# Phase ends of a four-layer graph network: split last norms, stores by pairs, an earlier mend, later clears of semaphores, factors copied by ScalarE

## The edit

1. `give_back` and its barrier are gone. The semaphores of a finished phase are put on a list, and `clear_past` clears them in the GpSimd program of a later phase, behind its last gather; one clear and one barrier stand at the end of the kernel.
2. In the phases that normalise (`gin`, `gcn2`, `hop`), ScalarE normalises tiles 0 to 3 of the last group and VectorE tiles 4 to 7.
3. The last group of a node or hop phase is stored by pairs of tiles, four DMAs of 256 KB in place of one of 1024 KB; in `gin` SyncE issues them, where ScalarE issued the store.
4. In the first hop `wrote` is raised once the run sums have landed; before, it waited for the products' stores too.
5. The factors of a group are copied by ScalarE at tile 6 of the group before; before, VectorE copied them at the group's start.

```diff
-    def give_back():
-        nc.clear_and_free_semaphores(taken)
-        nc.all_engine_barrier(sem_only=True)
-
-    ctx.callback(give_back)
+
+    ctx.callback(past.extend, taken)
     return sem
+
+
+def clear_past(nc, past):
+    nc.clear_and_free_semaphores(past)
+    past.clear()
...
                     gather(e, rows[b][:, t, :], table[:, :], tabs["other"][:, n:n + 1]).then_inc(got[b][t // Q], 16)
 
+                clear_past(nc, c.past)
                 e.wait_ge(fix_sum, 1)
                 e.wait_ge(wrote, 1)
...
-                for k in (3, 2, 1):
+                for k in (3, 2):
...
-                for b in range(R):
-                    e.wait_ge(put[b], 16 * uses(s, b))
-                    if first_hop:
-                        e.wait_ge(put_run[b], 16 * uses(s, b))
-                e.sem_inc(wrote, 1)
+                lg, lb = NG - 1, (NG - 1) % R
+
+                def pairs(view, rows, by, landed):
+                    for t in range(0, G, Q):
+                        e.wait_ge(by, lg * G + t + Q)
+                        e.dma_start(view[:, lg * G + t:lg * G + t + Q, :], rows[:, t:t + Q, :]).then_inc(landed, 16)
+
+                def all_landed(landed):
+                    for b in range(R):
+                        e.wait_ge(landed[b], 16 * (uses(s, b) + (G // Q - 1) * (b == lb)))
+
+                if first_hop:
+                    pairs(rows_of(runs), run[lb], summed, put_run[lb])
+                    all_landed(put_run)
+                    e.sem_inc(wrote, 1)
+                pairs(rows_of(out), made[lb], kept, put[lb])
+                all_landed(put)
+                if not first_hop:
+                    e.sem_inc(wrote, 1)
...
+        def last_store(e):
+            g, b = NG - 1, (NG - 1) % R
+            if hop:
+                e.wait_ge(scored, g + 1)
+                e.dma_start(tile_rows(scores, g), head[b][:, 2, :, :]).then_inc(put_scores[b], 16)
+            order = [(t, t < SHARED) for t in range(0, G, Q)]
+            if normed_out:
+                order = [(t, mine) for k in range(0, SHARED, Q) for t, mine in ((k, True), (SHARED + k, False))]
+            for t, mine in order:
+                if mine or not normed_out:
+                    e.wait_ge(normed, g * G + t + Q)
+                else:
+                    e.wait_ge(normed_too, t + Q - SHARED)
+                e.dma_start(out[:, g * G + t:g * G + t + Q, :],
+                            O[b][:, t:t + Q, 0:D] if hop else O[b][:, t:t + Q, :]).then_inc(put[b], 16)
...
             @block.scalar
             def _(e):
+                def copy_factors(g, b):
+                    if not first(g):
+                        if kind == "gin":
+                            e.wait_ge(factors, g - R + 1)
+                        else:
+                            e.wait_ge(normed if kind == "gcn1" else summed, (g - R + 1) * G)
+                    name = {"gin": "dinv", "gcn1": "dinv2", "gcn2": "degree"}[kind]
+                    if present is not None:
+                        e.activation(factor[b][:, 2, :], cols(present, g), ACT.Copy).then_inc(factored, 1)
+                    e.activation(factor[b][:, 0, :], cols(tables[name], g), ACT.Copy).then_inc(factored, 1)
...
+                        if summed_in and t == G - 2 and not (isinstance(g, int) and g == NG - 1):
+                            copy_factors(g + 1, (b + 1) % R)
...
-                        norm(*back(NG, NG % R, t, NORM))
+                        lg, lb, lt = back(NG, NG % R, t, NORM)
+                        if lg < NG - 1 or lt < SHARED:
+                            norm(lg, lb, lt)
 
             @block.vector
             def _(e):
-                def copy_factors(g, b):
-
-                    if kind == "gcn1" and not first(g):
-                        e.wait_ge(normed, (g - R + 1) * G)
-                    name = {"gin": "dinv", "gcn1": "dinv2", "gcn2": "degree"}[kind]
-                    if present is not None:
-                        e.tensor_copy(factor[b][:, 2, :], cols(present, g))
-                    e.tensor_copy(factor[b][:, 0, :], cols(tables[name], g)).then_inc(factored, 1)
...
                 if normed_out:
-                    ask(NG - 1, (NG - 1) % R)
-                    finish(NG - 1, (NG - 1) % R)
+                    g, b = NG - 1, (NG - 1) % R
+                    ask(g, b)
+                    finish(g, b)
+                    if next_end is not None:
+                        e.tensor_copy(O[b][:, SHARED:G, D:OW],
+                                      next_end[:, g * G + SHARED:NG * G].unsqueeze(2).broadcast_to([P, G - SHARED, H]))
+                    e.wait_ge(factors, g + 1)
+                    for t in range(SHARED, G):
+                        e.tensor_scalar(O[b][:, t, 0:D], O[b][:, t, 0:D], scale[b][:, t:t + 1], shift[b][:, t:t + 1],
+                                        ALU.mult, ALU.add).then_inc(normed_too, 1)
...
         gat_phase(nc, c, x3, tiled(x3), scores, edge_src, edge_dst, w["gat"], out, spill)
+        clear_past(nc, c.past)
+        nc.all_engine_barrier(sem_only=True)
```

More of the change, by code:

```diff
@@ L35 @@
 HALF = 4
+SHARED = 4
 EPS = 1e-5
@@ L99, in tile_rows, with semaphores @@
     return view[lo:hi, g * G:(g + 1) * G, :] if isinstance(g, int) else view[lo:hi, bass.ds(g * G, G), :]
-def semaphores(nc, ctx, name):
+def semaphores(nc, ctx, name, past):
     taken = []
@@ L152, in __init__ @@
         self.nc, self.s, self.ctx = nc, s, ctx
+        self.past = []
         T = s.T
@@ L176, in constants @@
     with ExitStack() as ctx:
-        sem = semaphores(nc, ctx, "consts")
+        sem = semaphores(nc, ctx, "consts", c.past)
         num = ctx.enter_context(nc.sbuf_tensor("num", [P, s.T], I32))
@@ L407, in __init__ @@
         self.c, self.edges, self.weight, self.moved = c, edges, weight, moved
-        sem = semaphores(nc, ctx, "weights")
+        sem = semaphores(nc, ctx, "weights", c.past)
         self.word = ctx.enter_context(nc.sbuf_tensor("weights_word", [P, W], F32))
@@ L455, in __init__ @@
         T = c.s.T
-        self.sem = sem = semaphores(nc, ctx, "src")
+        self.sem = sem = semaphores(nc, ctx, "src", c.past)
         def sb(n, shape, dt):
@@ L542, in sort @@
         with ExitStack() as ctx:
-            sem = semaphores(nc, ctx, "network")
+            sem = semaphores(nc, ctx, "network", c.past)
             def sb(n, shape, dt):
@@ L632, in __init__ @@
         T = c.s.T
-        self.sem = semaphores(nc, ctx, name)
+        self.sem = semaphores(nc, ctx, name, c.past)
         def sb(n, shape, dt):
@@ L1035, in sb @@
             return ctx.enter_context(nc.sbuf_tensor(f"{name}_{n}", shape, dt))
-        sem = semaphores(nc, ctx, f"{name}")
+        sem = semaphores(nc, ctx, f"{name}", c.past)
         flag = [sb(f"flag{b}", [P, G], F32) for b in range(R)]
@@ L1493, in node_phase @@
         eps_made = sem("eps_made") if kind == "gcn2" else None
+        normed_too = sem("normed_too") if normed_out else None
         got = got_semaphores(sem)
@@ L1560, in _ @@
                 if not scalar_stores:
-                    for k in (3, 2, 1):
+                    for k in (3, 2):
                         store(e, NG - k, (NG - k) % R)
+                last_store(e)
                 for b in range(R):
-                    e.wait_ge(put[b], 16 * uses(s, b))
+                    e.wait_ge(put[b], 16 * (uses(s, b) + (G // Q - 1) * (b == (NG - 1) % R)))
                     if hop:
@@ L1612, in norm @@
                         e.wait_ge(factors, g + 1)
-                        if next_end is not None:
+                        if next_end is not None and isinstance(g, int) and g == NG - 1:
+                            e.activation(O[b][:, 0:SHARED, D:OW],
+                                         next_end[:, g * G:g * G + SHARED].unsqueeze(2).broadcast_to([P, SHARED, H]), ACT.Copy)
+                        elif next_end is not None:
                             e.activation(O[b][:, :, D:OW], cols(next_end, g).unsqueeze(2).broadcast_to([P, G, H]), ACT.Copy)
@@ L1616, in norm @@
                                  bias=shift[b][:, t:t + 1]).then_inc(normed, 1)
-                    if t == G - 1 and scalar_stores:
+                    if t == G - 1 and scalar_stores and not (isinstance(g, int) and g == NG - 1):
                         store(e, g, b)
@@ L1654, in _ @@
                     e.activation(tables["root"][:, :], tables["degree"][:, :], ACT.Sqrt).then_inc(rooted, 1)
+                    e.wait_ge(rooted, 2)
+                if summed_in:
+                    copy_factors(0, 0)
                 run_groups(e, s, body)
@@ L1680, in add @@
                         if present is not None:
-                            e.wait_ge(factored, g + 1)
+                            e.wait_ge(factored, 2 * (g + 1))
                     if not (first(g) and n < 4):
@@ L1728, in finish @@
                 def finish(g, b):
+                    if kind == "gin":
+                        e.wait_ge(factored, g + 1)
```

(6 more changed lines are left out.)

## The program it belongs to

```python
def layernorm(x):  # rows, eps 1e-5
    return (x - mean(x)) / sqrt(var(x) + eps)

# L0, gin
h = (segment_sum(x[edge_col], edge_row) + x) @ W1 + b1
out0 = h @ W2 + b2
x = layernorm(x + out0)
# L1, two gcn convolutions with self loops, relu between
def gcn_conv(x, W):
    h = x @ W
    norm = dinv[src] * dinv[dst]
    return segment_sum(h[src] * norm[:, None], dst)
x = layernorm(x + gcn_conv(relu(gcn_conv(x, W1)), W2))
# L2, two weighted hops
h1 = segment_sum(edge_val[:, None] * x[edge_col], edge_row)
h2 = segment_sum(edge_val[:, None] * h1[edge_col], edge_row)
x = layernorm(x + concat([x, h1, h2]) @ W + b)
# L3, attention with 4 heads of 64
xt = (x @ weight).reshape(-1, 4, 64)
alpha = softmax(leaky_relu((xt[row] * attn_l).sum(-1) + (xt[col] * attn_r).sum(-1), 0.01), axis=1)
tmp = einsum('nh,nhd->nd', alpha[:n], xt[col[:n]])
x = layernorm(x + broadcast_over_heads(tmp))
```

## Where the time went without the edit

| | us or share |
|---|---|
| median of 3 runs | 5850.39 (5846.28 to 5864.44) |
| profiled execution, its own time | 5854.49 |
| its span in the profile | 5852.8 |
| GpSimd busy | 4180.9 (71%) |
| VectorE busy | 4081.3 (70%) |
| TensorE matmul busy | 3756.8 (64%) |
| ScalarE busy | 3263.4 (56%) |
| mean granted TensorE clock | 0.824 of full speed |

### Its profile

One profiled execution on the slowest core, in us unless ns is written; L12 is line 12 of the kernel. 1 busy time (PEld: TensorE's weight loads), 2 busy tenths in 40 slices (PEclk: granted clock), 3 DMA queues, 4 the chain that ended last, 5 costly groups with the idle time before them and its releaser, 6 DMA issues. The chain is left out here.

```text
span 5852.8 us, 89655 instructions
## 1 busy us (share of the span) xinstructions
PE 3756.8 (64%) x17737; PEld 2746.5 (47%) x17737; DVE 4081.3 (70%) x11994; ACT 3263.4 (56%) x8400; POOL 4180.9 (71%) x4331
## 2 busy tenths in 40 slices
PE   5664499910018882001888799979989985666664
PEld 1110287710017772000666577767767774444443
DVE  9777699967753335776999766656666665766766
ACT  9783276633235553322666665556657674556555
POOL 0777677767777776777777677767767777777775
PEclk9755699965559996555999999999999997888887
DMA  0666699956668885666999799888879984545544
GB/s 5 199 210 203 204 307 306 306 190 205 209 217 305 312 307 202 203 203 238 328 347 345 279 318 317 314 298 318 316 267 319 317 310 142 164 154 156 166 154 133
DMA packets 387704, 1432.78 MB, mean 245 GB/s; under 512 B 100152, under 2 KB 157028, under 8 KB 281300
## 3 DMA queue, kind: packets, MB, share of 16 engines
q1 hardware_dynamic: 179060, 883.50, 41.8%
q0 software_dynamic: 201424, 496.26, 28.0%
q10 hardware_dynamic: 7056, 51.38, 2.2%
HBM read 881.97 MB, written 569.72 MB: 248 GB/s over the span
## 5 line engine op out<-in xcount | busy, mean ns | idle before, releaser
L137 POOL DMA_INDIRECT gcn_e_rows<-z,dst_other x784 | 761.3, 971 | 278.3 <-issue 223.6
L1310 PE MATMUL hop_e_out_ps<-w_hop,hop_e_hT 128*128 128x260 f32 x3136 | 832.1, 388 | 0.0
L1594 PE MATMUL gcn_n_out_ps<-w_gcn,gcn_n_hT 128*128 128x256 f32 x3136 | 812.8, 382 | 0.0
L1127 ACT ACTIVATE gcn_e_run<-gcn_e_run_ps 128x256 f32<-128x256 f32 x784 | 300.9, 384 | 719.3 <-DVE gcn_e_run_ps L1100 688.8
L1194 PE MATMUL gcn_e_carry<-gcn_e_run,dst_fix 128*128 128x256 f32 x4 | 2.4, 715 | 1028.7 <-ACT gcn_e_run L1127 1028.7
L137 POOL DMA_INDIRECT gin_e_rows<-in_x,src_other x392 | 383.8, 979 | 271.4 <-POOLq L113 152.3
L1310 PEld LDWEIGHTS hop_e_out_ps<-w_hop,hop_e_hT 128*128 128x128 f32 x3136 | 538.4, 192 | 64.9 <-ACT hop_e_hT L1342 8.7
L1100 DVE SCALAR_TENSOR_TENSOR gcn_e_run_ps<-gcn_e_run_ps,gcn_e_flag,gcn_e_rows 128x256 f32<-128x256 f32 x784 | 386.4, 493 | 253.1 <-DMA gcn_e_rows<-z,dst_other 216.6
L1594 PEld LDWEIGHTS gcn_n_out_ps<-w_gcn,gcn_n_hT 128*128 128x128 f32 x3136 | 538.8, 192 | 41.7
L2021 PE MATMUL gat_out_ps<-w_gat,gat_hT 128*128 128x260 f32 x1568 | 532.1, 473 | 3.8 <-ACT gat_XT L2049 3.6
L1642 ACT ACTIVATE gcn_n_hT<-gcn_n_hT_ps 128x256 f32<-128x256 f32 x784 | 301.1, 384 | 406.9 <-PE gcn_n_hT_ps L1581 398.7
(11 more groups left out here) (371 smaller groups left out, 11027.9 us busy)
## 6 DMA issues: line engine op xcount, KB each, us to landing
gcn_n_X<-z SPq DMA_DIRECT2D x98, 1024.0 KB
runs<-gcn_e_run SPq DMA_DIRECT2D x96, 1024.0 KB
x<-gcn_n_O SPq DMA_DIRECT2D x49, 1040.0 KB
hop<-hop_e_made SPq DMA_DIRECT2D x49, 1040.0 KB
hop_e_first_made<-hop SPq DMA_DIRECT2D x49, 1040.0 KB
hops<-hop_e_made SPq DMA_DIRECT2D x49, 1040.0 KB
hop_n_X<-x SPq DMA_DIRECT2D x49, 1040.0 KB
z<-gin_n_O ACTq DMA_DIRECT2D x49, 1024.0 KB
```

What stands on the lines that cost most here:

```text
L137: return e.indirect_dma_start(out=out, out_offset=None, in_=table, in_offset=bass.IndirectOffsetOnAxis(ap=index, axis=0))
L1127: e.activation(run[b][:, t, :], run_ps[t % RUNS][:, 0:D], ACT.Copy).then_inc(copied, 1)
L1310: last = e.matmul(out_ps[o][:, 0:WIDE], hT[t % RINGS][:, k, :], weight[:, k, :], start=(k == 0), stop=(k == KC - 1))
L1594: last = e.matmul(dst, hT[o][:, k, :], weight[:, k, :], start=(k == 0 and bias is None), stop=(k == KC - 1))
```

## Expected

The prediction took GpSimd's gathers to set the pace, so only each phase's end, from last gather to next first, counts. Its terms, 10 + 4 + 4 + 3 + 3 = 24 us, gave 5826 us, range 5811 to 5840 us.

## Timing with the edit

The edit hardly moved the run time (-0.33%).

The changed kernel takes 5830.98 us (median of 10 runs, 5827.32 to 5844.0), the kernel before 5851.69 us (5846.28 to 5864.44): 20.7 us less. The ratio is 0.9967, 95% interval 0.9959 to 0.9974, so it is faster. The forecast was 5826 us, from 5811 to 5840.

What follows compares the result with a forecast made beforehand.

Steps and rivals of the forecast that it cites:

- The clears, 10 us: Between phases: moving the clears behind gathers and dropping their barrier, 15 SyncE waits of 11.5 us, takes 10 us off.
- the fear that they would hold back every mend by 1 us: Counter-case: clears in GpSimd's stream delay mends about 1 us in nine phases; with new tail waits, 5850 us; within 0.3%: 0.26.
- The mend of the first hop, 4 us: First hop's end: the mend no longer waits for the product store and starts about 4 us earlier; minus 4 us.
- Pairs where tiles come 1 us apart, 4 us: Ends of second hop and first gcn phase: a quarter-size last store lands some 2 us sooner; minus 4 us.
- The three normed phases, 3 us: Ends of the normed phases: split halves eight norms of 4.02 us, but stores fill the DMA engines; 1 each, minus 3 us.
- The factors, 3 us: Two short copies per group leave VectorE: tails 0.3 us faster in three phases, perhaps slightly quicker gathers; minus 3 us, an estimate.

## Looking back

### Why the prediction was right, and the one term that was not

The main cause of the 20.7 us (5851.69 to 5830.98 us, ratio 0.9967, 0.9959 to 0.9974) is that GpSimd, whose gathers set the pace, sits idle for less time between phases: 330.1 us at ten phase starts before, 309.7 us after, in the two profiles. The largest part, 12.6 us when moved alone (interval 7.6 to 18.7), is the clears of semaphores with their barriers; the earlier mend of the first hop and the last stores and norms share the rest.

- **The clears, 10 us.** The prediction read them from SyncE's 11.5 us in 15 waits at that barrier and held that all lie on the path. With the clears alone moved, the kernel took 12.6 us less; with them alone put back in the changed kernel, 12.7 us of the gain went; by GpSimd's gaps it is 12.4 and 10.5 us. The mechanism held, and 10 us was within what the times allow, if on the low side. What the prediction did not see is that 4.1 of the 11.5 us are one barrier, behind the first edge phase, where GpSimd had cleared and waited 3.2 us for VectorE; with the barrier gone VectorE was as late, and GpSimd went ahead without it. An ordinary boundary gave 0.7 us. Moved behind the last gather, the clears fall into time in which GpSimd waits for stores anyway, and the fear that they would hold back every mend by 1 us did not come true: ahead of the first mend the wait is 8.4 to 8.9 us in the six kernels with the clears moved and 7.7 and 8.0 us in the two without, and at the other edge phases it is 7.4 to 8.5 us in all.

- **The mend of the first hop, 4 us.** It now starts 0.28 us after its sum is ready instead of 4.33 us, as forecast. From the copy of the sum to the next phase it was 9.7 us with the clears alone and 6.1 us in the changed kernel: 3.6 us, for mend and pairs together. With only the mend put back it was 8.9 us, so 2.8 us of it are the mend's. The rest of the forecast was not to be had from the mend: with pair stores the products land sooner, and the waiting mend itself starts 3.4 us after its sum, not 4.3 us.

- **Pairs where tiles come 1 us apart, 4 us.** With one store put back, the next phase came 1.7 us later behind the first gcn nodes and 1.9 us later behind the second hop, 3.6 us in all. In one further kernel with pairs the first gcn nodes gained next to nothing (5.3 us from the last tile to the next phase, against 3.6 us elsewhere with pairs and 5.5 us with one store), so that half of it is less sure. In the changed kernel the last pair is waited for 1.5 to 2.4 us at six places, where the whole group was 3.3 to 4.5 us; the pairs of the first hop's run sums are an exception, with 3.6 us. The Trainium skill, "DMA: Bandwidth & Descriptors", section "Anatomy of one DMA — SWDGE (gpsimd) path", gives a fixed part of about 2.0 us, most of it the receipt of the last write; these stores go by SyncE's queue, and their 1.5 to 2.4 us lie around that figure, while the run sums' 3.6 us and a late pair of 3.2 us in one further kernel lie above it.

- **The three normed phases, 3 us.** The prediction said that norms halved from 4.02 us could not all be won, as the last two stores fill the DMA engines. That was right. From the last group's scale factors (the reciprocal) to the next phase it is 10.4, 10.7 and 10.5 us behind the gin, second gcn and hop nodes with the clears alone moved, and 9.0, 8.8 and 9.7 us in the changed kernel: 1.4, 1.9 and 0.8 us, 4.1 us in sum. The split of the norms and the pair stores do not add up here. With one store per last group it is 8.8, 8.5 and 9.7 us, with all norms on ScalarE 8.8, 8.8 and 9.6 us; either alone gives what both give, and behind the hop nodes the DMA engines are busy for 90% or more through 5.7 us on end.

- **The factors, 3 us: this term was wrong; no gain was found.** The prediction let faster tails and perhaps quicker gathers follow from two short copies taken off VectorE. With the copies put back on VectorE the kernel took 5830.74 us against 5830.98 us. The times alone would allow 3 us, but the gaps without the first hop's sum to 277.2 against 278.5 us, and the last scale factors of the gin phase come 12.6 to 15.0 us after the last gather where VectorE copies and 13.8 to 25.9 us where ScalarE does, so faster tails are not seen. In the first two node phases VectorE had time to spare: it waited 37.4 and 282.2 us for gathers. In the second gcn phase, where it is nearly always busy, the two copies took 17.0 us, and without them its wait for the load of Y rose from 17.8 to 33.3 us: the work removed turned into a wait for DMA. The gathers did not change either (974 to 983 ns in gin and 1034 to 1041 ns in gcn 2 over all kernels, whoever copies). The Trainium skill, "GPSIMD Engine Reference", section "Specifications", says that GpSimd shares its SBUF interfaces with VectorE, with contention from VectorE instructions in a 2-port mode or with two SBUF inputs. The node phases where VectorE adds two SBUF tiles have gathers of 0.97 to 1.04 us against 0.95 us in the hop phases, but the edge phases, where one of the tiles added lies in PSUM, have 0.97 to 0.99 us too, and no run here took the adds away, so the traces neither show nor rule out this cause.

The terms as measured, 12.6 for the clears, 2.8 for the mend, 3.6 for pairs behind the slow tiles and 4.1 in the normed phases, make 23.1 us; the measured 20.7 us has an interval of 15.2 to 24.0 us. That the forecast of 24 us came so near is in part luck: factors, mend and pairs were set too high by 4.6 us together, clears and normed phases too low by 3.7 us. The stated range of 5811 to 5840 us is also 2 and 3 us wider at its ends than half and one and a half times 24 us, by which it was explained.

What stays open is the gap behind the second gcn node phase. It was 25.9 to 32.7 us over eight kernels. From GpSimd's last gather to the last group's scale factors it is 17.1 to 19.3 us in the three kernels in which VectorE copies, and 21.8 to 22.8 us in four of the five in which ScalarE copies, but 17.9 us in the fifth. ScalarE's copies may leave VectorE further behind at the end of that phase, by some 4 us; one profile of each does not decide it, and the times (5830.74 and 5830.98 us) give it no support.

### What to carry to other kernels

Where one engine paces a chain of phases, add up its idle time from the last instruction of a phase to the first of the next: in this kernel that sum moved by 20.4 us when the time moved by 20.7 us. Read each edit from the last instruction ahead of what it changes, and compare several kernels: a whole gap moved by 12 us once where nothing had been edited. Clearing semaphores behind a barrier is serial time, 0.7 us at an ordinary boundary here, and a list that is cleared one phase later costs next to nothing where the clearing engine waits anyway. A barrier also makes the pacing engine wait for the slowest one to arrive, 3.2 us in one place here. Before work is taken off a busy engine, look at what it will wait for next: here it was a load, and the gain was none.

### What the runs showed that was not expected

Four clears with barriers stood at one boundary, and moving them made the gap there 4.8 us shorter; most of that was one barrier, at which SyncE waited 4.1 us and GpSimd 3.2 us while VectorE was on its way, and at the other three it waited 0.3 to 0.5 us. Why VectorE came late stays open. The split of the last norms and the stores by pairs each gave the whole gain of the normed phases without the other. And VectorE, busy almost throughout the second gcn node phase, gave nothing back: lighter by two copies per group, it waited 15.5 us longer for Y over 49 groups.
